# The end of p's step formed in PSUM and clamped by way of ScalarE's relu, in a parallel-in-time scan on eight cores

**Trace summary.** One profiled execution on the slowest core, in us unless ns is written; L12 is line 12 of the kernel. 1 busy time (PEld: TensorE's weight loads), 2 busy tenths in 40 slices (PEclk: granted clock), 3 DMA queues, 4 the chain that ended last, 5 costly groups with the idle time before them and its releaser, 6 DMA issues. The chain is left out here.

```text
span 104.0 us, 1807 instructions; the slowest of 8 cores (100.5 to 104.0 us)
## 1 busy us (share of the span) xinstructions
PE 72.8 (70%) x647; PEld 59.4 (57%) x647; DVE 67.8 (65%) x178; ACT 40.8 (39%) x106; POOL 8.9 (9%) x42
## 2 busy tenths in 40 slices
PE   5930799947697898991059999856599999132660
PEld 5920799934597697760059896523365798022320
DVE  0079992276806628085993095999886999999360
ACT  1374510031430652486286067867756000172000
POOL 7179800000000000000000000000000000000000
PEclk9998557995555999999755999999999999965555
DMA  1696000000000000000000000000000000000022
GB/s 56 111 308 256 3 0 0 0 0 9 0 0 3 6 0 0 0 6 0 0 0 0 0 0 0 0 6 0 0 0 3 0 6 0 0 0 0 0 101 101
DMA packets 2216, 2.54 MB, mean 24 GB/s; under 512 B 544, under 2 KB 1696, under 8 KB 2080
## 3 DMA queue, kind: packets, MB, share of 16 engines
q1 hardware_dynamic: 1776, 2.36, 7.2%
q10 hardware_dynamic: 432, 0.07, 0.4%
HBM read 1.91 MB, written 0.52 MB: 23 GB/s over the span
## 5 line engine op out<-in xcount | busy, mean ns | idle before, releaser
L560 PE MATMUL sums<-tanh_q,coup 128*128 128x128 f32 x64 | 9.7, 324 | 6.0 <-ACT tanh_q L400 6.0
L450 PE MATMUL mixed<-x_t,weight 128*128 128x128 f32 x64 | 10.1, 335 | 4.9 <-DVE weight L679 4.9
L560 PEld LDWEIGHTS sums<-tanh_q,coup 128*128 128x128 f32 x64 | 9.5, 239 | 6.7 <-ACT tanh_q L400 6.2
L450 PEld LDWEIGHTS mixed<-x_t,weight 128*128 128x128 f32 x64 | 9.9, 250 | 5.2 <-issue 5.2
L353 ACT ACTIVATE tanh_z<-sums 128x128 f16<-128x128 f32 (+2 forms) x8 | 2.3, 291 | 21.3 <-PE sums L457 21.3
L441 PE MATMUL unread<-ones 128*128 128x128 f32 x54 | 8.8, 337 | 1.1 <-POOL ones L629 1.1
L441 PEld LDWEIGHTS unread<-ones 128*128 128x128 f32 x54 | 8.5, 249 | 1.3 <-POOL ones L629 1.1
L576 PEld LDWEIGHTS sums<-tanh_step,coup_half 128*128 128x128 f16 x96 | 5.5, 98 | 3.3 <-DVE tanh_step L788 2.8
L731 DVE TENSOR_TENSOR_SCAN p_z<-keep_z,p_from_z,mixed 128x32 f16<-128x32 f32 (+2 forms) x16 | 3.3, 272 | 6.3 <-PE mixed L457 6.3
L400 ACT ACTIVATE tanh_q<-point 128x512 f32<-128x512 f32 x6 | 3.8, 630 | 9.2 <-DVE point L816 5.2
L576 PE MATMUL sums<-tanh_step,coup_half 128*128 128x128 f16 x96 | 6.4, 219 | 1.0 <-DVE tanh_step L788 1.0
(11 more groups left out here) (159 smaller groups left out, 164.1 us busy)
## 6 DMA issues: line engine op xcount, KB each, us to landing
coup<-coupling SPq DMA_DIRECT2D x1, 1024.0 KB, 8.4
x_t<-x SPq DMA_DIRECT2D x2, 256.0 KB, 6.5
out<-y SPq DMA_DIRECT2D x2, 256.0 KB, 2.1
place<-cond SPq DMA_DIRECT2D x1, 256.0 KB, 3.8
eye<-identity ACTq DMA_DIRECT2D x1, 64.0 KB, 5.0
start<-cond_of ACTq DMA_DIRECT2D x1, 2.0 KB, 3.7
neuron<-neuron_of SPq DMA_DIRECT2D x1, 2.0 KB, 6.1
bias_t<-bias ACTq DMA_DIRECT2D x1, 2.0 KB, 5.9
```

The lines of the kernel that those rows point to most:

```text
L450: m = t.matmul(mixed[h][:, c], weight[:, k, P * c:P * (c + 1)], x_t[:, k, steps(h)], start=c == k == 0, stop=c == k == NC - 1)
L560: t.matmul(into[:, c], coup[:, j, P * c:P * (c + 1)], tanh_q[0][:, h, j], start=c == j == 0, stop=False)
```

**Old kernel.**

| what | value |
|---|---|
| time, median of 3 (lowest, highest) | 106.67 us (106.32, 106.68) |
| the profiled execution's own time, and its span | 105.79 us, 104.0 us |
| spans of the eight cores | 100.5 to 104.0 us |
| busy: PE, VectorE (DVE), ScalarE (ACT), GpSimd (POOL) | 72.8, 67.8, 40.8, 8.9 us |
| shares of the chain that ended last: DVE, PE, ACT | 25%, 14%, 2% |
| granted TensorE clock, mean of the stretches 82 to 91 and 91 to 97 us | 1.00 and 0.56 |

**Computes.**

```python
def _derivative(q, p, drive, coupling, bias):
    i_couple = jnp.tanh(q) @ coupling.T
    dq = q - q ** 3 / 3.0 - p + drive + i_couple + bias
    dp = EPSILON * (q + ALPHA - BETA * p)
    return (dq, dp)
...
# _rk4_step: k1..k4 of both, DT = 0.01, EPSILON 0.08, ALPHA 0.7, BETA 0.8
q_next = q + DT / 6.0 * (dq1 + 2 * dq2 + 2 * dq3 + dq4)
p_next = p + DT / 6.0 * (dp1 + 2 * dp2 + 2 * dp3 + dp4)
q_next = jnp.clip(q_next, -CLAMP, CLAMP)      # CLAMP = 20
p_next = jnp.clip(p_next, -CLAMP, CLAMP)
...
# reference(x (8,256,512), cond (8,512), coupling (512,512), bias (512,))
x = x + _L0_cond_ref(x, cond_2048, 1, 1)      # linear interpolation of x along its last axis at cond
x = x + _L1_cond_ref(cond_2048, cond_2048, x, L1_cond_coupling, L1_cond_bias)   # scan of _rk4_step over 256 steps, traces q
```

**Patch.** For p in the sweep, the own parts are scaled by 1/2048 in the product instead of in the copy (`own_p` becomes fp16). The p end is collected in the PSUM bank `sums[h][1]` during stages 2 and 3, together with the share of p itself, by an fp32 product with a scaled diagonal. ScalarE reads that bank twice with relu, for what lies above and below the clamp; TensorE then subtracts both (bf16) and the guess of the next step (fp32) in the same bank, and ScalarE copies the result to `p_miss`. The three VectorE operations per block, ScalarE's `p_end` copy and the 16 filler products of `stay_warm(WARM_PATH)` are gone. The 16 products that sum `p_miss` by cells are split into two times 8, one set for each block. GpSimd prepares more scaled diagonals and two small constants before the sweep.

```diff
@@ -53,9 +53,9 @@
 P_BACK = P_REACH * BETA
 OWN_SCALE = 2048.0
 OWN_UNIT = 1.0 / OWN_SCALE
-OWN_TERMS = {1: [("q", -OWN_UNIT), ("p", 1.0)],
-             2: [("q", OWN_UNIT), ("q", P_BACK * OWN_UNIT), ("p", -P_BACK), (1, -OWN_UNIT)],
-             3: [("p", 1.0), ("p", -P_BACK + 2.0 * P_BACK * P_BACK), ("q", -P_BACK * (1.0 + 2.0 * P_BACK) * OWN_UNIT),
+OWN_TERMS = {1: [("q", -OWN_UNIT), ("p", OWN_UNIT)],
+             2: [("q", OWN_UNIT), ("q", P_BACK * OWN_UNIT), ("p", -P_BACK * OWN_UNIT), (1, -OWN_UNIT)],
+             3: [("p", OWN_UNIT), ("p", (-P_BACK + 2.0 * P_BACK * P_BACK) * OWN_UNIT), ("q", -P_BACK * (1.0 + 2.0 * P_BACK) * OWN_UNIT),
                  (1, OWN_UNIT), (1, 2.0 * P_BACK * OWN_UNIT), (2, -2.0 * OWN_UNIT)]}
 
 
@@ -81,6 +81,10 @@
 P_TERMS = [(of, weight) for of, whole, share in zip(("q", 1, 2, 3), (1.0, 2.0, 2.0, 1.0), P_SHARE)
            for weight in (whole, share / P_SIXTH - whole) if abs(weight) > 1e-9]
 P_PSUM = P_SIXTH / (P_REACH * OWN_SCALE)
+P_STAY = float(round(P_KEPT / P_PSUM))
+P_TERMS = [("p", (P_KEPT / P_PSUM - P_STAY) / (P_BACK * OWN_SCALE))] + P_TERMS
+P_READY = {"p": 1, "q": 1, 1: 2, 2: 3, 3: 4}
+P_PARTS = {1: [], 2: [term for term in P_TERMS if term[0] in ("p", "q", 1)], 3: [term for term in P_TERMS if term[0] in (2, 3)]}
 OWN_SCALES = sorted({scale for terms in (*OWN_TERMS.values(), P_TERMS) for _, scale in terms})
 P_UNIT = DT * EPSILON
 P_CELL = {m: float(np.float16((1.0 - np.exp(-EPSILON * BETA * m * DT)) / (2.0 * BETA))) for m in LEVELS}
@@ -90,7 +94,7 @@
 HALF_MAX = 60000.0
 
 
-WARM_UP, WARM_PATH = 11, 16
+WARM_UP = 11
 
 
 SWEEP_BOUND = 1e-2
@@ -164,9 +168,13 @@
         tanh_q = [blocks(f"tanh_q{i}") for i in range(2)]
         force = blocks("force")
         tanh_step = sb("tanh_step", [P, NB, NC, TB], FP16)
-        own_of = {of: sb(f"own_{of}", [P, NB, NC, TB], BF16 if of == "p" else FP16) for of in ("q", "p", 1, 2, 3)}
+        own_of = {of: sb(f"own_{of}", [P, NB, NC, TB], FP16) for of in ("q", "p", 1, 2, 3)}
         own_eye = {scale: sb(f"own_eye{i}", [P, P], BF16) for i, scale in enumerate(OWN_SCALES)}
-        p_end, q_end = (blocks(n) for n in ("p_end", "q_end"))
+        q_end = blocks("q_end")
+        p_over, p_under = (sb(n, [P, NB, NC, TB], BF16) for n in ("p_over", "p_under"))
+        kept_eye, next_eye = (sb(n, [P, P]) for n in ("kept_eye", "next_eye"))
+        over_eye, under_eye = (sb(n, [P, P], BF16) for n in ("over_eye", "under_eye"))
+        over_bias, under_bias = (sb(n, [P, 1]) for n in ("over_bias", "under_bias"))
         tanh_square = sb("tanh_square", [P, NC, T])
 
         growth, miss, p_felt = (sb(n, [P, NC, T + 1]) for n in ("growth", "miss", "p_felt"))
@@ -254,8 +262,8 @@
         own_ready = per_block("own_ready")
         p_turned = per_block("p_turned")
         mean_ready = per_block("mean_ready")
-        p_part_ready = per_block("p_part_ready")
-        p_end_ready = per_block("p_end_ready")
+        p_beyond_ready = per_block("p_beyond_ready")
+        p_off_ready = per_block("p_off_ready")
         q_end_ready = per_block("q_end_ready")
         tanh_square_ready, growth_ready, miss_ready, p_miss_ready = (sem(n) for n in (
             "tanh_square_ready", "growth_ready", "miss_ready", "p_miss_ready"))
@@ -388,8 +396,7 @@
                             act.wait_ge(path_ready, 1)
                             act.wait_ge(p_even_set, 1)
                             a.activation(own_of["q"][:, h], q[:, :, steps(h)], ACT.Copy, scale=P_REACH * OWN_SCALE).then_inc(own_ready[h], 1)
-                            a.activation(own_of["p"][:, h], p[:, :, steps(h)], ACT.Copy, scale=P_BACK).then_inc(own_ready[h], 1)
-                            a.activation(p_end[:, h], p[:, :, steps(h)], ACT.Copy, scale=P_KEPT).then_inc(p_part_ready[h], 1)
+                            a.activation(own_of["p"][:, h], p[:, :, steps(h)], ACT.Copy, scale=P_BACK * OWN_SCALE).then_inc(own_ready[h], 1)
                         if k:
                             act.wait_ge(point_ready[h], k)
                         else:
@@ -417,6 +424,13 @@
                                          scale=-1.5 * CELL, bias=size[8][:, 0:1]).then_inc(cell_growth_ready, 1)
 
 
+                for h in range(NB):
+                    act.wait_ge(p_turned[h], 1)
+                    a.activation(p_over[:, h], sums[h][1][:], ACT.Relu, scale=P_PSUM, bias=over_bias[:, 0:1]).then_inc(p_beyond_ready[h], 1)
+                    a.activation(p_under[:, h], sums[h][1][:], ACT.Relu, scale=-P_PSUM, bias=under_bias[:, 0:1]).then_inc(p_beyond_ready[h], 1)
+                for h in range(NB):
+                    act.wait_ge(p_off_ready[h], 1)
+                    a.activation(p_miss[:, :, after(h)], sums[h][1][:], ACT.Copy, scale=P_PSUM).then_inc(p_miss_ready, 1)
                 act.wait_ge(change_ready, 1)
                 a.activation(norm_tmp[:], change[:, :, 1:], ACT.Square, scale=1.0 / SWEEP_BOUND).then_inc(norm_step, 1)
                 act.wait_ge(norm_step, 1)
@@ -576,18 +590,23 @@
                                 m = t.matmul(into[:, c], coup_half[:, j, P * c:P * (c + 1)], tanh_step[:, h, j],
                                              start=False, stop=c == j == NC - 1, skip_group_check=True)
                         m.then_inc(sums_ready[h], 1)
+                        own_p = sums[h][1][:].rearrange("p c t -> p (c t)")
+                        for of, scale in P_PARTS[k]:
+                            pe.wait_ge(own_ready[h], P_READY[of] + 1)
+                            t.matmul(own_p, own_eye[scale][:], own_of[of][:, h].rearrange("p c t -> p (c t)"), start=(of, scale) == P_TERMS[0], stop=False, skip_group_check=True)
                         if k == STAGES - 1:
-                            for of, scale in P_TERMS:
-                                if of == k:
-                                    pe.wait_ge(own_ready[h], 2 + k)
-                                m = t.matmul(sums[h][1][:].rearrange("p c t -> p (c t)"), own_eye[scale][:], own_of[of][:, h].rearrange("p c t -> p (c t)"),
-                                             start=of == "q" and scale == 1.0, stop=of == k)
-                            m.then_inc(p_turned[h], 1)
-                stay_warm(WARM_PATH)
-
-                pe.wait_ge(p_miss_ready, NB)
-                for j in range(CELL):
-                    m = t.matmul(p_sums, eye_brief[:], middle(p_miss, 1 + j), start=j == 0, stop=j == CELL - 1)
+                            t.matmul(sums[h][1][:], kept_eye[:], p[:, :, steps(h)], start=False, stop=False, skip_group_check=True).then_inc(p_turned[h], 1)
+                for h in range(NB):
+                    own_p = sums[h][1][:].rearrange("p c t -> p (c t)")
+                    pe.wait_ge(p_beyond_ready[h], 2)
+                    t.matmul(sums[h][1][:], next_eye[:], p[:, :, after(h)], start=False, stop=False, skip_group_check=True)
+                    t.matmul(own_p, over_eye[:], p_over[:, h].rearrange("p c t -> p (c t)"), start=False, stop=False, skip_group_check=True)
+                    t.matmul(own_p, under_eye[:], p_under[:, h].rearrange("p c t -> p (c t)"), start=False, stop=True, skip_group_check=True).then_inc(p_off_ready[h], 1)
+                for h in range(NB):
+                    pe.wait_ge(p_miss_ready, h + 1)
+                    for j in range(CELL):
+                        m = t.matmul(p_sums[:, :, h * CELLS // NB:(h + 1) * CELLS // NB], eye_brief[:], middle(p_miss, h * TB + 1 + j, CELLS // NB),
+                                     start=h == j == 0, stop=False, skip_group_check=True)
                 m.then_inc(p_summed, 1)
 
                 for i in range(ROUNDS):
@@ -637,10 +656,14 @@
             g.memset(p_kept[:, :, 1:], P_KEPT)
             g.memset(p_cell_kept[:, :, 1:], P_KEPT ** CELL)
             g.memset(tally[:], 0.0)
+            g.memset(over_bias[:], SHIFT - CLAMP)
+            g.memset(under_bias[:], -SHIFT - CLAMP)
             g.memset(p[:, :, T:], 0.0).then_inc(consts_set, 1)
             pool.wait_ge(eye_loaded, 16)
             for scale in OWN_SCALES[OWN_BY_ACT:]:
-                e = g.tensor_scalar(own_eye[scale][:], eye[:], scale, None, ALU.mult)
+                g.tensor_scalar(own_eye[scale][:], eye[:], scale, None, ALU.mult)
+            for to, scale in ((kept_eye, P_STAY), (next_eye, -1.0 / P_PSUM), (over_eye, -1.0 / P_PSUM), (under_eye, 1.0 / P_PSUM)):
+                e = g.tensor_scalar(to[:], eye[:], scale, None, ALU.mult)
             e.then_inc(own_eyes_ready, 1)
             pool.wait_ge(eye_loaded, 16)
             for i in range(4):
@@ -797,16 +820,6 @@
                     dve.wait_ge(mean_ready[h], 2)
                     v.scalar_tensor_tensor(lift[:, h], mean[:, h], MEAN_SHARE, cubic[:, h], ALU.mult, ALU.subtract).then_inc(lift_ready[h], 1)
 
-            def end_p(h):
-
-                dve.wait_ge(p_part_ready[h], 1)
-                dve.wait_ge(p_turned[h], 1)
```

(9 more changed lines are left out.)

**Effect.** The kernel now needs 3.6% less time.

The changed kernel took 102.36 us (median of four, 102.10 to 103.25) against 106.50 us (106.09 to 106.68), a ratio of 0.9639 with a 95% interval of 0.9555 to 0.9722. Beside it once more on another chip, in five rounds, it took 103.64 against 107.22 us, 0.9671 (0.9622 to 0.9719). Medians in us are over all executions, some of which are slower by a per cent or so whatever the kernel, and each ratio is over the fast ones alone, so that a ratio is not the quotient of the medians beside it.

The account below looks back on a forecast made before the run. The prediction took VectorE to bound the kernel where the change acts: 106.67 us, less 3.58 for six operations, plus 0.2 of wait, about 103.3 us, between 102.5 and 104.6, with a chance of 0.93 of faster.

Parts of the forecast that it names:

- six operations: VectorE's chain between q_end of block 0 and of block 1: the six operations ending p's step leave, 3.58 us less.
- Pushed products: TensorE: p terms may push the next products by 0.2 us in stage 2, the last coupling by 0.4 in stage 3.
- p's new chain: TensorE and ScalarE, from block 1's part ending at 83.2 us: sums end at 87.6, VectorE asks at about 87.8.
- The allowance: VectorE's wait for the sums of p's chain, taken as just in time: 0.2 us allowed.
- way to a slower time: Granted clock falls to half before stage 3's coupling and p's chain are over: about 108 us; chance of slower 0.04.

**Why the prediction was right, and which terms were off.**

**The main cause.** The change took six operations out of VectorE's queue at a place where that queue sets the end of the kernel: add, clamp and subtract for p's end, for each of the two blocks, between VectorE's operations for q_end (the end of q's step) of block 0 and of block 1. From the second stage of the sweep to the last products of TensorE the chain that ended last before is VectorE's, but for two tanh passes of ScalarE, and around p's end it has no gap. The timeline before, with the three operations of block 0:

```profile
81.13 0.68 DVE L655 SCALAR_TENSOR_TENSOR q_end<-sums,lift 128x512 f32<-128x512 f32 x1
...
82.92 0.68 DVE L655 SCALAR_TENSOR_TENSOR p_end<-sums,p_end 128x512 f32<-128x512 f32 x1
83.64 0.43 DVE L806 TENSOR_SCALAR p_end<-p_end 128x512 f32<-128x512 f32 x1
84.10 0.69 DVE L808 TENSOR_TENSOR p_miss<-p_end,p 128x512 bf16<-128x512 f32 x1
```

Before, 5.36 to 5.37 us lay between the starts of the two q_end, after it 1.78 to 1.79; from the first of them to the last VectorE operation it was 20.29 to 20.31 us and is 16.75 to 16.76, on every core, about 3.55 us less. With only those six put back into the changed kernel, their result unused, it took 107.30 us against 107.36 for the kernel before (ratio 1.0010, 0.9961 to 1.0060), and 20.29 to 20.31 us again.

**The size.** The prediction took 3.58 us off, put 0.2 us back and said 103.3 us. The traces show about 3.55, that is 3.58 off and 0.03 back. In absolute time the first median, 102.36 us, is 0.14 us under the low end of 102.5, since the medians of the first pair differed by 4.14 us; but its ratio times the 106.67 us that the prediction started from is 102.8. A second comparison of the same two kernels on another chip gave 103.64 against 107.22 us, a ratio of 0.9671, and so 103.2; 3.55 of 107.22 us gives 0.967. The 0.6 us between 4.14 and 3.55 need no cause in the change: the interval of the first ratio, 0.9555 to 0.9722, holds 0.967. Block 1's first point of the sweep starts anywhere from 60.9 to 65.2 us in the profiled cores of both kernels, and the slowest core sets the time.

**Pushed products.** The prediction let the added products of p delay the last coupling (TensorE's sixteen products for block 1 in stage 3) by 0.4 us, harmlessly. It wasn't delayed at all: the last coupling started 0.86 us before q_end of block 0 before and 0.87 after. The five products of stage 2 fell into TensorE's waits, and in stage 3 three brief products and one in fp32 took the place of seven brief ones; so it is one more brief product per block, where the prediction counted about two. An fp32 product of 128x512 took about 0.87 us on the chain against about 0.21 for a bf16 one. The profile records one such fp32 product twice: the 1.02 us that the prediction read as two products are one, and its price of 0.87 us for each was right. The Trainium skill, "FP8 and Floating Point Precision", section "TensorE Precision Notes", gives true fp32 four passes through the array; by that rule four times 0.21, about 0.84 us, is an estimate, and the trace agrees.

**p's new chain.** The forecast was a chain over TensorE and ScalarE that is just in time, about 0.2 us ahead of VectorE, with 0.2 us of wait allowed. It is just in time: the sums end 4.76 to 4.78 us after q_end of block 1 starts, VectorE could use them at 4.79 (as in the kernel before) and starts on them at 4.80 to 4.81. Without the clamp's two ScalarE passes and two products per block the stretch to the end took 16.72 us instead of 16.75, so the clamp costs 0.03; with 1.16 us more of ScalarE in the chain it took 1.16 more. The allowance was mis-sized by 0.17 us, and that it came so close is in part luck, as two misses nearly cancel. TensorE was done with block 1's stage 3 at 82.68 us, not at 83.2 (0.15 us of this is the earlier start on this core), mostly because the last coupling wasn't pushed. But the chain from there to the last sum took 4.86 us, not 4.4. Its first parts were as forecast, ScalarE's two passes 1.30 us and the three products 1.46, against 1.3 and 1.4. The end of its path was not: the prediction had one more ScalarE pass and then eight sum products, 1.7 us together. In the trace that pass runs beside the sums, and TensorE takes the sums of both blocks one after the other, 32 products in 2.10 us. Block 0's stand in its queue behind block 1's subtraction; another order was not run.

**The clock.** The way to a slower time was a clock that falls once the filler products are gone. It didn't fall there: in the changed kernel p's own products fill TensorE instead (2.94 of the 3.0 us from 82 to 85), and the granted clock is 1.00 up to the last of the sums. With the filler taken out of the kernel before, TensorE was idle for 3.80 us and its clock 0.50 after it, and the time stayed the same (ratio 1.0001, 0.9948 to 1.0053): the sixteen sums took 2.05 us against 2.04 at full clock, and VectorE wanted them 2.6 us after their end. That doesn't carry over to the new chain, which has no slack and fp32 products in it. Fp32 products do follow the clock: at the start of the sweep before, 32 of 128 columns kept TensorE busy for 6.00 us at a mean granted clock of 0.62, and the next block's 32 for 3.57 us at 1.00. What a fall within p's new chain would cost was not run.

**What the operations cost where they were.** Of VectorE's three, the clamp took 0.43 us and the two that read two tensors 0.68 and 0.69. The Trainium skill, "VectorE: DVE Perf Modes", section "Mode 2×_2P", says that an operation with a single SBUF source can use both read ports even in fp32, and one with two tensors can't; the rows agree in kind, at 1.6 times and not 2. By these rows the clamp was the smallest of the three shares; moving it alone was not run.

**What to carry to other kernels.**

When one engine's queue sets the end without gaps, an operation taken from that queue pays its whole duration, even if other engines do far more work for it: here TensorE and ScalarE run a chain of their own from 82.7 to 87.5 us so that VectorE is spared 3.58 us. Before moving work, find the instruction that wants its result and count the time up to there; here that was `p_cell_felt`, behind a scan of 2.31 us, and the new chain used up all of it. From then on the moved chain binds as well: with its clamp left out only 0.03 us was gained, so the next microsecond has to be found in both.

**What the runs showed that was not expected.**

The sums of p_miss don't follow TensorE's clock. Sixteen bf16 products of 64 columns, read at a step of 16 elements, took 2.04 us at a granted clock of 1.00 and 2.05 at 0.50, 0.13 each, and 32 products of 32 such columns, without a gap, 2.10 us, about half as much each. Sixteen dense products of 128 columns took 1.06 us at full clock. So it isn't the granted clock that sets them, and their time grows with the columns read. The Trainium skill, "SBUF — State Buffer", section "Door 1: The DMA port swizzle (why `[64,N]` ≈ `[32,N]`)", says that accesses pay for each new 16-byte line; the step here is 32 bytes, which fits, but no run changed the step, and the cause stays open.

From q_end of block 0 on, times repeat to 0.01 us over eight cores and over repeats of a kernel (20.29 to 20.31, 16.74 to 16.76), while block 1's first point starts up to 4 us apart from core to core (60.79 to 64.80 us with the clamp left out). In these profiles the cores differ by what happens ahead of block 0's first point.
